# Attention on one core: the PSUM banks of the scores and of the ring, four and three before, three and four after

**Profiler page.** How to read it: one execution, slowest core, us unless ns; L and a number is a source line. 1 busy time by engine, 2 the same in 40 slices (tenths; PEclk the granted TensorE clock), 3 DMA queues, 4 the chain that set the end, 5 groups by cost and what they waited for, 6 DMA issues and landing times. The chain is left out here.

```text
span 6380.2 us, 97770 instructions
## 1 busy us (share of the span) xinstructions
PE 5726.3 (90%) x24940; PEld 1842.9 (29%) x24940; DVE 5240.8 (82%) x6585; ACT 4349.7 (68%) x6882; POOL 4956.1 (78%) x3376
## 2 busy tenths in 40 slices
PE   5999999999999999999999999868888888888878
PEld 2222222222222222222222222223333333333335
DVE  7777777777777777777777777559999999999986
ACT  3777766777767677777677777666666666666633
POOL 2888887888888888888788888627877877877851
PEclk8999999999999999999999999979999999999989
DMA  1000000000000000000000000014444444444421
GB/s 64 0 1 1 0 1 1 1 1 0 1 1 0 2 0 1 1 0 1 1 0 1 0 0 1 4 54 141 143 141 145 143 142 143 142 144 141 146 77 53
DMA packets 80501, 293.39 MB, mean 46 GB/s; under 512 B 6725, under 2 KB 8560, under 8 KB 79728
## 3 DMA queue, kind: packets, MB, share of 16 engines
q1 hardware_dynamic: 78988, 289.68, 13.2%
q10 hardware_dynamic: 1252, 0.64, 0.0%
HBM read 279.81 MB, written 10.49 MB: 45 GB/s over the span
## 5 line engine op out<-in xcount | busy, mean ns | idle before, releaser
L373 POOL TENSOR_TENSOR prob_sums<-prob_sums,probs 128x512 f32<-128x512 f32 x2560 | 3255.4, 1272 | 534.8 <-ACT probs L511 358.0
L511 ACT ACTIVATE probs<-scores,qk_scale 128x512 f32<-128x512 f32 x4096 | 2497.6, 690 | 985.3 <-PE scores L572 961.0
L401 DVE TENSOR_REDUCE block_max<-ring 128x1 f32<-128x512 f32 x4096 | 2602.8, 685 | 620.9 <-PE ring L551 611.6
L551 PE MATMUL ring<-k_stack,q_stack 96*128 96x512 f16 x4096 | 1570.1, 389 | 124.7 <-DVE k_stack L412 82.1
L1204 POOL TENSOR_TENSOR l_state_c<-l_state,l_bc_rows 128x1024 f32<-128x1024 f32 x512 | 1203.7, 2360 | 401.3 <-DVE l_state L1166 396.5
L585 PE MATMUL out_acc<-probs,v_tiles 128*32 128x512 f32 x8192 | 1478.9, 606 | 38.6 <-POOL prob_sums L373 30.1
L572 PE MATMUL scores<-q_stack,k_stack 98*128 (+1 forms) x4096 | 1404.5, 384 | 39.4 <-DVE q_stack L422 22.1
L586 PE MATMUL out_acc<-probs,ones_sq 128*1 128x512 f32 x2560 | 1308.1, 592 | 0.0
L1166 DVE TENSOR_TENSOR_SCAN l_state<-l_decay,l_h_in 128x1024 f32<-128x1024 f32 x512 | 1170.1, 2285 | 16.6
L984 PE MATMUL l_y_acc<-l_state_c,l_ident 128*128 128x512 f32 x2048 | 1023.2, 634 | 178.4 <-POOL l_state_c L1204 178.3
L1096 ACT ACTIVATE l_decay<-l_delta,l_A 128x504 f32<-128x504 f32 x1024 | 669.7, 706 | 377.4 <-DVE l_state L1166 229.4
(11 more groups left out here) (220 smaller groups left out, 3956.0 us busy)
## 6 DMA issues: line engine op xcount, KB each, us to landing
l_bc_rows<-l_bc_dram SPq DMA_DIRECT2D x256, 1024.0 KB, 5.1
x_all<-in_x SPq DMA_DIRECT2D x4, 2048.0 KB, 15.0
out<-out_tile SPq DMA_DIRECT2D x32, 256.0 KB, 2.0
l_bc_dram<-l_bc_rank SPq DMA_DIRECT2D x32, 64.0 KB, 4.9
conv_wt<-in_l_wt SPq DMA_DIRECT2D x1, 576.0 KB, 22.6
conv_wr<-in_l_wr SPq DMA_DIRECT2D x1, 576.0 KB, 3.6
qk_w<-in_qk_w ACTq DMA_DIRECT2D x1, 256.0 KB
l_w_in<-in_l_w_in SPq DMA_DIRECT2D x1, 256.0 KB
```

The lines of the kernel that those rows point to most:

```text
L373: nc.gpsimd.tensor_tensor(PA[:, q, :], src(0) if i == 0 else PA[:, q, :], src(e), ALU.add).then_inc(sum_done, 1)
L401: nc.vector.reduce_max(M8[:, n % DT, n // DT:n // DT + 1], bank, AX.X).then_inc(free, 1)
L511: nc.scalar.activation(P[:, j % NP, k, :], S[:, 2 * (j % 2) + k, :], ACT.Exp, scale=t.qk_scale[:, 1:2]).then_inc(exp_done, 1)
L551: m = nc.tensor.matmul(bank, QS[nh % 2][0:96, bass.ds(nc_ * CH + (n % DT) * 128, 128)], KS[nh % 2][0:96, (n // DT) * CH:(n // DT + 1) * CH ...
```

**Timings so far.**

| what | value |
|---|---|
| time, median of 3 (lowest to highest) | 6381.86 us (6375.63 to 6384.35) |
| profiled execution, its own time | 6382.09 us |
| its span | 6380.2 us |
| mean granted clock of PE | 0.965 |
| PE busy | 5726.3 us (90%) |
| DVE busy | 5240.8 us (82%) |
| POOL busy | 4956.1 us (78%) |
| ACT busy | 4349.7 us (68%) |

**Reference program.**

```python
def _L0_conv_ref(x, gn_w, gn_b, qkv_w, qkv_b, proj_w, proj_b):
    B, C, H, W = x.shape                      # 4, 128, 64, 64
    nh = NUM_HEADS                            # 4
    hd = C // nh                              # 32
    xn = group_norm(x, gn_w, gn_b)
    qkv = jnp.einsum('oc,bchw->bohw', qkv_w, xn) + qkv_b[None, :, None, None]
    qkv = qkv.reshape(B, 3, nh, hd, H * W)
    q, k, v = (qkv[:, 0], qkv[:, 1], qkv[:, 2])
    attn = jnp.einsum('bhcd,bhce->bhde', q, k) * C ** (-0.5)
    attn = jax.nn.softmax(attn, axis=-1)
    out = jnp.einsum('bhde,bhce->bhcd', attn, v).reshape(B, C, H, W)
    out = jnp.einsum('oc,bchw->bohw', proj_w, out) + proj_b[None, :, None, None]
    return out + xn
```

**Patch.** The scores have three banks in place of four, taken one after the other; the ring has four in place of three, and its layout is worked out for four. The score of tile e now waits until the exponential of tile e-3 is done (of e-4 before). The order of instructions on PE, ACT, DVE and POOL stays as it was.

```diff
-BANKS = 3
+BANKS = 4
+SBANKS = 3
...
-        S, A, O = pst("scores", [128, 4, CH]), pst("ring", [128, BANKS, CH]), pst("out_acc", [128, CH])
+        S, A, O = pst("scores", [128, SBANKS, CH]), pst("ring", [128, BANKS, CH]), pst("out_acc", [128, CH])
...
-            for s, k in ((ring_free[0], 1), (ring_free[1], 1), (ring_free[2], 1), (exp_done, 4), (pv_done, 2 * SLOTS), (sum_done, ADDS), (o_copied, 1), (primed, 1)):
+            for s, k in (*[(f, 1) for f in ring_free], (exp_done, 4), (pv_done, 2 * SLOTS), (sum_done, ADDS), (o_copied, 1), (primed, 1)):
...
-                            nc.scalar.activation(P[:, j % NP, k, :], S[:, 2 * (j % 2) + k, :], ACT.Exp,
+                            nc.scalar.activation(P[:, j % NP, k, :], S[:, (2 * j + k) % SBANKS, :], ACT.Exp,
...
-            exf, ex, sm, oc = Tally(), Tally(4), Tally(ADDS), Tally(1)
+            ex, sm, oc = Tally(4), Tally(ADDS), Tally(1)
...
-                pe.wait_ge(exp_done, exf.next())
                 e = 2 * j + i
-                m = nc.tensor.matmul(S[:, 2 * (j % 2) + i, :], KS[h % 2][0:98, e * 128:(e + 1) * 128], QS[h % 2][0:98, cols(c)], start=True, stop=True)
+                pe.wait_ge(exp_done, ex.value(e - SBANKS + 1 if e >= ET % SBANKS else e - ET % SBANKS + 1))
+                m = nc.tensor.matmul(S[:, e % SBANKS, :], KS[h % 2][0:98, e * 128:(e + 1) * 128], QS[h % 2][0:98, cols(c)], start=True, stop=True)
```

More of the change, by code:

```diff
@@ L643, in chunk @@
                     sm.n += ADDS
-                heads(pe, chunk, lambda h: rc.per([lays[h, 1, more]]) + [(mc, 1), (mrd, 1), (exf, ET), (ex, ET), (sm, ADDS), (oc, 1)])
+                heads(pe, chunk, lambda h: rc.per([lays[h, 1, more]]) + [(mc, 1), (mrd, 1), (ex, ET), (sm, ADDS), (oc, 1)])
                 for k in range(SLOTS - sum(len(x) for x in slot_late.values()), SLOTS):
@@ L664, in _ @@
             rc.advance(prologue)
-            batches(pe, batch, rc.per(batch_lays) + [(xb, 1), (vr, 1), (mc, CHUNKS), (mrd, CHUNKS), (exf, ET * CHUNKS), (ex, ET * CHUNKS),
+            batches(pe, batch, rc.per(batch_lays) + [(xb, 1), (vr, 1), (mc, CHUNKS), (mrd, CHUNKS), (ex, ET * CHUNKS),
                                 (sm, ADDS * CHUNKS), (oc, CHUNKS)])
```

**Estimate beforehand.** PE was taken as the attention's engine with least slack. A ring gain of 1.0 us per chunk (128 us) less a score bank cost of 0.6 us (77 us) gave about 51 us less: 6330 us, between 6240 and 6430 us.

**After the run.** Change in run time: +0.32%.

| kernel | median of its runs, us | lowest to highest | ratio to before (95% interval) |
|---|---|---|---|
| before | 6382.57 | 6375.63 to 6385.74 | 1 |
| after | 6401.28 | 6398.21 to 6406.74 | 1.0032 (1.0021 to 1.0042) |

The profiled execution took 6401.28 us, with a span of 6399.4 us and a granted clock of 0.970 (before 0.965). The 19 us lie in the attention: from the first score to the last chunk's first score, the starts of the score matmuls give 3955.4 us before and 3975.6 us after, for 127 chunks, so 31.14 and 31.30 us per chunk. The granted clock in the attention, 160 to 3940 us, is 0.99 in both traces, so the clock doesn't make the difference.

What follows compares the result with a forecast made beforehand.

Steps and rivals of the forecast that it cites:

- the waits on the ring: PE's weight loads of the maxima, held by reductions and the low-part split: estimated at about 2 us of PE per chunk.
- half of that: The fourth ring bank's gain, since DVE still has to follow the bursts: 1.0 us per chunk, 128 us in all.
- the wait behind the split: PE's wait for a ring bank behind the low-part split, read as worth 0.5 to 0.6 us of PE.
- the 1 us at tile 25: Behind the high-part split the fourth score waits for the first of ten exponentials: about 1 us, half already taken before.
- the score bank's price: What losing the fourth score bank adds to the attention: 0.6 us per chunk, 77 us.
- its two terms: Score waits behind the high-part split, about 1 us less half, and behind the reciprocal, 0.1 to 0.2 us.
- costs only where ACT is behind: Claim on scores waiting for exponentials: 11.8 us in the stretch, against 43.2 us in which ACT waits for PE.
- The way to the slower side: PE tied closer to ACT at every slot, ACT starving more often: 0.4 us per chunk more, 6433 us; slower had chance 0.32.

Runs made afterwards that it cites:

- block cut, four and three: The kernel before, with two of the three activations of the high-part split left out in the chunks: 6331.32 us, 0.9921 of before.
- block cut, three and three: Three score banks and three ring banks, with two of the high-part split's three activations left out in the chunks: 6366.57 us, 0.9976 of before.
- block cut, three and four: The kernel after, with two of the three activations of the high-part split left out in the chunks: 6303.11 us, 0.9877 of before.

**Why the prediction was wrong.**

The forecast was 6330 us, 51 us faster than before; measured were 6401.28 us, 19 us slower. The time lies inside the stated range, 6240 to 6430 us, but the direction was wrong. The words used below: a chunk is 512 queries of one head, 128 of them follow each other, and each has 32 key tiles, counted from 0, with one score matmul each. The ring's banks take the maxima matmuls of the next chunk, which DVE reduces. In a chunk's high-part split ACT takes the next head's queries and keys out of a ring bank with three activations, and in the low-part split DVE then works out the low parts of the same numbers from that bank.

The main cause: with three score banks PE has to wait for ACT's exponentials where four banks carried it over, and the worst place is the score of tile 25 in each chunk, behind three activations that keep ACT from exponentials for 2.08 us. Taken alone, the lost score bank made the kernel 73 us slower (6452.84 us with three score banks and the ring left at three). The fourth ring bank gave only about 53 us of it back, which leaves the measured 19 us. With two of those three activations left out, the order turned: the new division was then 28 us faster than the old one (6303.11 against 6331.32 us).

How the two waits exchange, per chunk. The numbers are worked out from the starts of PE's score and maxima matmuls in the middle 96 chunks: the mean gap to the one before, less the smallest such mean that any of the seven kernels (the six here and the one with the three activations spread out) has at that place, added up. The gap ahead of the next chunk's first score is not in it; there the six lie within 0.02 us, but for the fourth row, which has 0.10 us more. The wait is put down to the score or maximum that came late, so what other matmuls between the two waited for is in it.

| kernel | late maxima | late scores | sum |
|---|---|---|---|
| before, four scores and three ring | 1.90 us | 0.03 us | 1.93 us |
| three scores, three ring | 0.91 us | 1.60 us | 2.51 us |
| after, three scores and four ring | 0.03 us | 2.20 us | 2.23 us |
| block cut, four and three | 1.37 us | 0.02 us | 1.39 us |
| block cut, three and three | 0.92 us | 0.89 us | 1.81 us |
| block cut, three and four | 0.12 us | 1.20 us | 1.32 us |

Point by point:

- The forecast put the waits on the ring at about 2 us of PE per chunk. Nearly right: 1.90 us came ahead of maxima, 0.50 of it behind the low-part split, and 0.21 of it not the ring's: between tiles 5 and 6 the last matmuls into `out_acc` wait for POOL's sum, and start 0.10 us behind its end on the mean.
- It gave the fourth ring bank half of that, 1.0 us per chunk or 128 us in all. This step failed, and it turned the forecast round. The bank took away nearly all that was left of the wait, and still gave about 53 us, 0.41 us per chunk. The lost score bank had already halved the wait ahead of maxima, to 0.91 us: the 0.50 us behind the low-part split are gone with three ring banks too, since DVE ends that split while PE stands at tile 25, and so are the 0.21 us for POOL; the reductions account for the other 0.28. Of the 0.91 us that were left another 0.60 came back as later scores (1.60 to 2.20 us), so that a middle chunk gained 0.28 us; the last chunk of a head gained more, 35.52 to 34.40 us. The forecast had even used the wait behind the split twice: within the 2 us of which the ring bank was given half, and as half of the 1 us at tile 25 that was taken off the score bank's price. It treated the two waits as separate terms to be added. They are two limits on one in-order queue: time saved at the one is partly waited out at the other.
- It put the lost score bank at 0.6 us per chunk, 77 us. Right in size, 73 us or 0.57 us per chunk, and right in its two terms. With the score bank taken away alone the fourth score behind the high-part split, tile 25's, comes 1.00 us late, with about 1 us forecast; the old wait of 0.50 us behind the low-part split has indeed gone, and the score behind ACT's reciprocal, tile 15's, is 0.15 us late, with 0.1 to 0.2 us forecast. That the whole came out right is in part luck: 0.42 us at tiles 5, 19 and 29 were not foreseen, nor were 0.49 us that the other waits of the maxima lost, and the two nearly cancel. With two of the three activations left out the score bank's price fell from 73 to 35 us.
- With the fourth ring bank added the same places cost more: 1.29 us at tile 25 and 0.37 us at tile 15. PE comes there earlier, and ACT by less: against three ring banks the score of tile 24 starts 0.56 us earlier, but the exponential that tile 25 waits for ends only 0.28 us earlier. That is where the ring bank's gain went.
- It said that the lost score bank costs only where ACT is behind. That is not so. Of the 2.20 us of late scores, some 0.8 us stand where ACT takes the exponentials as soon as they come: 0.29 us at tile 29, as much at tile 25 (what is left there of 1.29 us once two of the three activations are gone and ACT is not late), and 0.06 to 0.09 us at each of tiles 5, 13 and 19. There the scores come in such quick order that the fourth finds the first one's bank still read.
- The way to the slower side that was named, PE tied closer to ACT so that the ring's gain is only a wait that moves, is what happened, but at 0.16 us per chunk more and not 0.4. The middle chunks are 0.28 us longer; the gain outside them helps, since the last chunk of a head is 0.91 us shorter than before.

What stays open: how much the bank would give the ring if the scores kept four, which takes nine banks with `out_acc` and was not run; and, since the run that kept ACT's work whole and only spread it brought a larger cost of its own, how much of the fall from 73 to 35 us is the block's length beyond tile 25 and how much ACT's smaller work.

The Trainium skill, "Perfetto Trace Analysis", section "Optimization Strategy", says that a gap which repeats on the engine that should be saturated can mean that SBUF or PSUM is short. The trace agrees that the gap repeats, 1.29 us ahead of tile 25 on the mean of 96 chunks; the runs add that the buffer which was short before and the one which is short after are different ones.

**What to carry to other kernels.**

When one in-order engine waits for two others through two sets of buffers, its waits are not terms to be added: move a buffer from one set to the other only after asking how much of the saved wait the other consumer will ask for anyway, and measure each half of such a change alone. Count the buffers against the longest stretch in which their consumer does something else and against the quickest burst of their producer, not against the mean pace: here exponentials follow each other 0.6 us apart, but three banks lost 1.29 us ahead of the fourth score behind 2.08 us of other work, and 0.29 us at a fourth score that came when the first one's bank, busy for 1.10 us, was not yet free. And before such a stretch is broken up, look at who waits for its end: here spreading it cured the stall that was aimed at and cost 131 us at the next engine.

**What the runs showed of the hardware.**

Nothing of the chip itself was unexpected. One reading is worth keeping: between the end of an exponential and the start of the score that it released lies little. In the profile after, the score of tile 25 starts 0.06 us behind the recorded end of the exponential of tile 22, in each of the 96 middle chunks, and so do those of tiles 5, 13, 15, 19 and 29 behind the exponentials that they wait for. In the timeline after, exponentials start at 1512.43 us in a row of three that takes 1.84 us, so about 0.6 us apart though each is shown as 0.69 us long, and the score released by the first starts at 1513.18 us. The stall is the time until that exponential ends, and not a delay of the semaphore.
